# GpSimd's order in the merge stage: deviation, weights, next bias in place of next bias, weights, deviation

**Profile.** How to read it: one execution, slowest core, us unless ns; L and a number is a source line. 1 busy time by engine, 2 the same in 40 slices (tenths; PEclk the granted TensorE clock), 3 DMA queues, 4 the chain that set the end, 5 groups by cost and what they waited for, 6 DMA issues and landing times.

```text
span 1919.6 us, 26582 instructions
## 1 busy us (share of the span) xinstructions
PE 1852.7 (97%) x9314; PEld 1235.7 (64%) x9314; DVE 1458.1 (76%) x2510; ACT 1070.4 (56%) x1895; POOL 1080.3 (56%) x429
## 2 busy tenths in 40 slices
PE   7999997999999999999999999779999999999997
PEld 6888884555555455545555445667888888888886
DVE  6455765787888888887888747667887888888976
ACT  4222223666666666666666774546655655655654
POOL 1000003799999998989999884664333433433332
PEclk9999999999999999999999999999999999999999
DMA  7658549333333444343332224884010110110110
GB/s 268 224 213 246 203 165 220 69 76 67 68 65 87 89 89 89 89 83 85 67 68 63 92 89 140 276 272 140 23 45 32 57 44 22 66 44 22 44 45 24
DMA packets 120693, 200.08 MB, mean 104 GB/s; under 512 B 11126, under 2 KB 43894, under 8 KB 120054
## 3 DMA queue, kind: packets, MB, share of 16 engines
q1 hardware_dynamic: 120572, 198.58, 36.1%
HBM read 122.43 MB, written 75.50 MB: 103 GB/s over the span
## 4 chain that ended last, share of the span: by engine, by line
PE 88%; DMA 4%; SPq 2%; ACT 2%; POOL 2%; issue 1%; DVE 1%; DVEq 0%; POOLq 0%; ACTq 0%
PE att_sm L230 14%; PE prj_pj L599 12%; PE att_st L908 12%; PE att_o L922 12%; PE att_st L1764 9%; PE att_sm L1764 9%; PE att_den L935 4%; PE att_den L1784 3%; PE att_st L1784 3%; PE att_sm L1784 3%; PE att_o L1784 3%; DMA mrg_xt<-in_x 2%; ACT att_probs L832 1%; PE att_sm L1465 1%; PE prj_tp L613 1%
## 5 line engine op out<-in xcount | busy, mean ns | idle before, releaser
L237 DVE TENSOR_REDUCE att_mx<-att_sm 128x1 f32<-128x512 f32 x1024 | 626.9, 682 | 159.1 <-PE att_sm L230 158.9
L832 ACT ACTIVATE att_probs<-att_st 128x512 f32<-128x512 f32 x1024 | 523.2, 604 | 277.2 <-PE att_st L908 273.6
L796 POOL TENSOR_TENSOR att_psum<-att_probs 128x2048 f32<-128x2048 f32 x94 | 430.3, 4578 | 131.6 <-ACT att_probs L832 131.6
L230 PE MATMUL att_sm<-att_ks,att_qs 96*128 96x512 f32 x1024 | 431.4, 423 | 14.5 <-DMA att_qs<-att_m_rows 13.4
L1621 POOL TENSOR_TENSOR ffn_a<-ffn_a,ffn_v 128x512 f32<-128x512 f32 x128 | 220.5, 1722 | 369.5 <-DVE ffn_v L1634 369.5
L908 PE MATMUL att_st<-att_qs,att_ks 98*128 98x512 f32 x1024 | 392.4, 405 | 4.3 <-ACT att_probs L832 3.8
L230 PEld LDWEIGHTS att_sm<-att_ks,att_qs 96*128 96x128 f32 x1024 | 193.2, 189 | 196.2 <-issue 88.0
L792 POOL TENSOR_TENSOR att_psum<-att_psum,att_probs 128x2048 f32<-128x2048 f32 x62 | 285.2, 4600 | 9.2 <-POOL att_psum L792 0.5
L922 PE MATMUL att_o<-att_probs,att_vg 128*32 128x512 f32 x2048 | 245.4, 597 | 0.0
L908 PEld LDWEIGHTS att_st<-att_qs,att_ks 98*128 98x128 f32 x1024 | 191.3, 190 | 77.9 <-ACT att_probs L832 35.9
L1570 ACT ACTIVATE ffn_g<-ffn_v,mrg_lower_bias 128x512 f32<-128x512 f32 x128 | 92.8, 725 | 226.1 <-DVE ffn_v L1634 223.1
(11 more groups left out here) (173 smaller groups left out, 3241.6 us busy)
## 6 DMA issues: line engine op xcount, KB each, us to landing
att_qs<-q_hi SPq DMA_DIRECT2D x64, 256.0 KB, 9.4
att_ks<-k_hi SPq DMA_DIRECT2D x32, 512.0 KB, 9.8
prj_xt<-in_x SPq DMA_DIRECT2D x8, 1024.0 KB, 11.7
k_hi<-prj_kh SPq DMA_DIRECT2D x8, 1024.0 KB, 5.0
k_lo<-prj_kl SPq DMA_DIRECT2D x8, 1024.0 KB, 7.6
v<-prj_vt SPq DMA_DIRECT2D x8, 1024.0 KB, 4.3
att_qs<-q_lo SPq DMA_DIRECT2D x32, 256.0 KB, 8.4
att_ks<-k_lo SPq DMA_DIRECT2D x16, 512.0 KB, 14.5
```

Of the source, the lines that this page charges most:

```text
L230: nc.tensor.matmul(self.sm_ps[i % RING][:], self.qs[g][0:STACK, half, j, st * P:(st + 1) * P], self.ks[g][0:STACK, j, th * NT:(th + 1) * N ...
L237: nc.vector.tensor_reduce(self.mx2[h % 2][:, i // SB, i % SB:i % SB + 1], self.sm_ps[i % RING][:], AX_X, ALU.max).then_inc(self.sm_read, 1)
L796: nc.gpsimd.tensor_tensor(total[:], probs[:, e % PS], probs[:, e % PS + 1], ALU.add).then_inc(sum_done, 1)
L832: nc.scalar.activation(probs[:, s % PS, j], st_ps[(GH * s + j) % SCORES % RING][:], ACT.Exp, scale=SCALE).then_inc(exp_done, 1)
```

**Starting point.**

- median of 3 runs: 1923.89 us (1922.68 to 1924.41)
- the profiled execution: 1921.39 us, span 1919.6 us
- TensorE busy in the span: 1852.7 us (97%)
- GpSimd (POOL) busy in the span: 1080.3 us (56%)
- 1192 to 1292 us, in the merge: PE, DVE, ACT, POOL busy: 78.65, 63.08, 51.15, 61.84 us
- the same stretch: DMA share, granted TensorE clock: 0.86, 0.97

**Computes.**

```python
x = x + tanh(g_xattn[0]) * xattn(layernorm(x), ctx)          # 16 heads; ends with out @ w_o.T + b_o
x = x + tanh(g_ffn[0]) * ffn(layernorm(x))
def _layernorm(x, axis=-1, eps=1e-05):
    m = jnp.mean(x, axis=axis, keepdims=True)
    v = jnp.var(x, axis=axis, keepdims=True)
    return (x - m) / jnp.sqrt(v + eps)
# ffn: h = x @ w1 + b1 (512 -> 2048), rounded to 1/256, a piecewise-linear GELU,
#      rounded again, then @ w2 + b2, rounded
```

**Change tried.** In each round of the merge, GpSimd waits for the aggregates and makes the deviation of chunk n first, then the low half of the weights, and adds the bias to chunk n+1's x last. The wait for this chunk's first product (`po_done`) is gone from GpSimd. Loads, stores and the other engines' programs are as they were.

```diff
@@ -1317,17 +1317,16 @@
     @block.gpsimd
     def _(pool):
         for n in range(NCH):
-            pool.wait_ge(mg.po_done, TT * n + 1)
-            if n + 1 < NCH:
-                mg.add_bias(pool, n + 1)
-            pool.wait_ge(mg.share_hi, n + 1)
-            nc.gpsimd.tensor_tensor(mg.share(mg.w2_lo, n), mg.share(mg.w2_raw, n), words(mg.share(mg.w2_hi, n)),
-                                    ALU.subtract).then_inc(mg.share_lo, 1)
             pool.wait_ge(mg.consts, 7)
             pool.wait_ge(mg.aggr_done, TT * n + TT)
             nc.gpsimd.tensor_tensor(rstd[:, 0], mv[:, :, 1], consts_t[:, 0], ALU.add).then_inc(mg.rstd_done, 1)
             pool.wait_ge(mg.rstd_done, 2 * n + 1)
             nc.gpsimd.tensor_tensor(rstd[:, 1], rstd[:, 0], consts_t[:, 1], ALU.pow).then_inc(mg.rstd_done, 1)
+            pool.wait_ge(mg.share_hi, n + 1)
+            nc.gpsimd.tensor_tensor(mg.share(mg.w2_lo, n), mg.share(mg.w2_raw, n), words(mg.share(mg.w2_hi, n)),
+                                    ALU.subtract).then_inc(mg.share_lo, 1)
+            if n + 1 < NCH:
+                mg.add_bias(pool, n + 1)
 
     def square(act, n):
         act.wait_ge(mg.xn_done, TT * n + TT)
```

**Outcome.** The kernel needs nearly the same time, 0.34% more.

| | before | after |
|---|---|---|
| median, us | 1923.29 (1919.44 to 1924.87, 8 runs) | 1929.60 (1927.88 to 1931.78, 8 runs) |
| ratio to before, 95% interval | | 1.0034 [1.0023, 1.0045] |
| profiled span, us | 1919.6 | 1927.1 |
| residual adds of chunk 1 start, us | 1187.02 | 1188.41 |
| residual adds of chunk 14 start, us | 1300.67 | 1306.07 |

The kernel is slower by 6.3 us in the medians. The merge's first matmul starts at 1174.33 us, 0.14 us later than before, so nearly all of the difference arises in the merge and right behind it.

A forecast was written before the change was run, and what follows sets the result against it. It took a loop of waits through the load of x to bound the merge, replaced by a 9.0 us loop: 3.4 us more over 13 chunks, 1.2 at the start, 0.7 at the end, so 5 us slower: 1928.5 us, range 1922 to 1932.

The forecast's parts named there:

- The loop that it drew: Merge, after the change: residual adds, statistics, deviation, low half of weights, next chunk's bias, next residual adds; 9.0 us a chunk.
- What bounded the merge before: Merge before: a loop of waits through the load of x, GpSimd waiting 40.9 us in all; 8.74 us a chunk.
- The wait for x goes: GpSimd in the merge: x for the next chunk should land before GpSimd asks for it, ending 40.9 us of waits.
- The new loop's length: Merge round: 3.08 us to the deviation, 1.77 for it, 4.12 for weights and bias; 9.0 us, 0.26 more a chunk.
- The deviation's first step at 1.02 us: GpSimd's deviation in each merge round: first step takes 1.02 us as VectorE's 1.19 us o_lo subtraction lies across it.
- The start of the loop: Merge, chunk 1: residual adds start at 1188.3 in place of 1187.02, 1.2 us more.
- The tail: End of merge: last normalizing, now beside GpSimd's weights, makes the feed-forward wait some 0.7 us more.
- The strongest other side: Merge: GpSimd's step precedes o_lo subtraction (0.2 us), weights and bias unstretched; 8.0 us a chunk, 1916 us; faster 0.10.

**Why the prediction was right.**

The prediction said 1928.5 us, 5 us slower, and the kernel measured 1929.6 us against 1923.3, ratio 1.0034 [1.0023, 1.0045]. The loop that it drew is the one the trace shows. One of its terms had no reason behind it and came true, and the last round and what follows it were sized too small.

The main cause: moving the bias adds behind this chunk's deviation took the wait for the load of x away, 40.9 us of GpSimd's time in all. But putting them behind the weights too (GpSimd's low half of the feed-forward's weights) made a new loop with no slack in it: residual adds, statistics, deviation, weights, bias, residual adds of the next chunk. One turn of it takes 8.98 us (adds at 1206.43 and 1215.41), and the old loop took 8.74 us a chunk on average. With the weights put back ahead of the deviation and the bias left behind it, the kernel took 1912.5 us, 17.1 us less than the changed one, at 7.55 us in most rounds. So the change is made of a part that gains some 11 us against the kernel before, the bias, and a part that costs 17 us, the weights. The 17 us are not the weights' time alone. In that kernel VectorE's subtraction for the low half of the attention output (the o_lo subtraction) no longer falls onto the deviation either, and another loop sets the 7.55 us in exchange, as the trace reads: VectorE's normalizing, 2.95 us beside the bias adds, then 3.40 us of ScalarE's work on its result and on the next high half, then the o_lo subtraction, then the next normalizing.

- **What bounded the merge before.** The prediction said the load of x did, through GpSimd's order. It holds: the kernel before without this load from chunk 3 on took 1912.35 us, 9.9 us less. The gain is far below the 40.9 us waited, because another wait takes over: with the load gone most rounds took 7.55 us, the pace of the loop through ScalarE just named. GpSimd waited 3.8 to 7.7 us for the load in every second round, and 1.2 to 1.8 us in nearly all the others.
- **The wait for x goes.** It holds: 40.9 us became none. With half of each x load left out from chunk 3 on, the changed kernel took 1929.7 us, the same as with it.
- **The new loop's length.** Expected 9.0 us a chunk, from 3.08 to the deviation, 1.77 for it, 4.12 for weights and bias. Measured 3.09 (1206.43 to 1209.52), 1.78 (to 1211.30) and 4.11 (to the next adds at 1215.41): 8.98. Over 13 chunks, from the adds of chunk 1 to those of chunk 14, it was 117.66 us against 113.65, or 4.0 us more against 3.4 predicted. Two of the rounds were 9.3 us long.
- **The deviation's first step at 1.02 us.** The prediction took it from the first round, where VectorE's o_lo subtraction lay across it, and put it into every round without a reason. Its own rows had 0.20 us for the second round, in which the subtraction had waited for ScalarE and started behind the step (VectorE, the kernel before):

```profile
1190.57 1.23 DVE L1206 TENSOR_TENSOR mrg_o_lo<-mrg_o_lo,mrg_o_hi 128x1024 fp32r<-128x1024 f32 x1 [0.61 <-ACT mrg_o_hi L1200]
```

  After the change the step took 1.02 us in 12 of the 14 rounds that have this subtraction, so the term came true, by luck in part. With the subtraction cut to a quarter of its columns, the step took 0.22 us and the kernel 1920.3 us, so this overlap alone is 9.3 us of the changed kernel, more than all that it lost: at 1920.3 us the forecast's range of 1922 to 1932 would have been missed. The Trainium skill, "SBUF — State Buffer", section "Who interferes with whom", says that GpSimd and VectorE share a pair of ports under an exclusive lock, and that a VectorE instruction with two inputs in SBUF contends with a GpSimd one that reads SBUF. By that rule, the trace agrees: GpSimd's step ends 0.06 us after the subtraction does (1210.54 and 1210.48), and so it does with the subtraction cut (1211.40 and 1211.34).
- **The start of the loop.** Chunk 1's adds were expected 1.2 us later, and came 1.39 us later, of which 0.14 us is the later start of the merge.
- **The tail was mis-sized.** The prediction's terms add up to 5.3 us, which it put down as 5 (1928.5 is 4.6 above its median of 1923.89), with 0.7 us for what comes behind chunk 14's adds, all of it for the last normalizing. That normalizing took 1.87 us beside GpSimd's weights in place of 1.00 us. But the round from chunk 14's adds to chunk 15's was put at nothing, though it was a short one before: 7.55 us (1300.67 to 1308.22) became 8.79 us (1306.07 to 1314.86), 1.24 us more. So the last normalizing ended 7.55 us later. The transposes behind it started only 6.12 us later, because before, TensorE was still at the feed-forward's first matmuls for 1.48 us after the normalizing had ended. Most of the rest comes back where the feed-forward branches on a count that VectorE casts last. These are the casts on VectorE's timeline, before and then after, and from the chain of waits the gap on TensorE that is there after the change only:

```profile
1319.96 0.14 DVE L1748 CAST mrg_count<-att_st 1x1 int32<-1x1 f32 x1
```

```profile
1327.50 0.14 DVE L1747 CAST mrg_count<-att_st 1x1 int32<-1x1 f32 x1
```

```profile
1328.03 1.20 issue
1329.23 3.06 PE att_sm L1763 x12
```

  Before, TensorE had matmuls to do until 1321.86, 1.90 us after the cast began. After, they were over 0.53 us after it began, and the next started 1.73 us after it. With half of x left out of the changed kernel that was 1.77 us, and 1.75 us with the short subtraction, the two others with such a gap. So TensorE is through here 7.37 us later, of the 7.5 us between the two profiled spans. No run changed the branch.
- **The strongest other side** was 8.0 us a chunk and 1916 us, if GpSimd's step got in ahead of the subtraction and normalizing did not stretch the weights and the bias. It did not happen. VectorE goes on to the subtraction in program order as soon as the aggregates are made, if ScalarE's high half is there. In the new loop it is: ScalarE ended it at 1208.70, before the aggregates, as the adds wait for GpSimd and not for the normalizing. So the subtraction starts 0.23 us ahead of GpSimd's step (1209.29 and 1209.52). With the step at 0.22 us, as the cut subtraction gave it, a round took 8.21 us.

**What to carry to other kernels.**

On an engine that works in program order, ask of every instruction in a round two things: what it waits for, and who waits for what stands behind it. The instruction that nobody in the round waits for belongs where the engine is idle anyway: here the weights' 1.27 us fit into 3.12 us of idle time ahead of the deviation, and put behind it they, and the o_lo subtraction that then falls onto the deviation, made the launch 17 us longer. When a change takes a wait away, draw the loop that is left and add up its rows before counting the wait as gain. And when a duration in that sum comes from one round in which another engine's instruction lay across it, read what releases that instruction, and whether it will be ready in the new order.

**What the runs showed of the hardware.**

- VectorE's busy time rose from 63.08 to 76.28 us in 100 us of the merge, with nothing added to its work. Two normalizing instructions took 1.00 us in all with GpSimd idle, and 2.79 us beside GpSimd's weights and bias, and this is counted as busy. The o_lo subtraction went the other way, from 1.6 to 2.4 us in most rounds, where it lay beside GpSimd's instructions, to 1.19 us. A busy share that rises may be waiting in another form. VectorE's idle time fell by the same 13.2 us; its two longest waits (for whom, us in total, times, longest) before, and then after, from 1192 to 1292 us:

```profile
DVE mrg_xn L1427 <- POOL mrg_rstd L1330: 23.3, 10, 4.7
DVE mrg_o_lo L1206 <- ACT mrg_o_hi L1200: 6.4, 11, 0.6
```

```profile
DVE mrg_xt L1399 <- POOL mrg_xt L1158: 12.8, 11, 1.2
DVE mrg_xn L1426 <- POOL mrg_rstd L1324: 10.1, 11, 1.0
```

- A load of 512 KB took 6.8 us from issue to landing in this stage of the kernel before and one of 256 KB took 6.0 us; in the changed kernel it was 6.5 and 5.8 us. Half the bytes took 0.7 to 0.8 us off the landing.
- The granted clock of TensorE in those 100 us was 0.97 before and 0.91 after, with TensorE busy 78.65 and 81.78 us. These are means over both of its levels: from 1202 to 1212 us both kernels had 1.00 (2.4 GHz), from 1242 to 1252 us 0.78 before and 0.72 after, partly at 1.2 GHz. With the changed kernel's order and the short o_lo subtraction it was 0.97. TensorE was not in the chain of waits there after the change, and no run asked for the cause.
